# VectorE adds all channels of the input statistics; the joining stage's spreading matmuls take 128 rows

**Profile.** The page is one execution under the profiler, slowest core; times in us unless marked ns, Lnnn a source line. Parts: engine busy times, 40 slices in busy tenths (PEclk is TensorE's granted clock), DMA queues, the critical chain, the costliest instruction groups (busy, mean ns, idle before and its releaser), DMA issues. The chain is left out here.

```text
span 4662.2 us, 77329 instructions
## 1 busy us (share of the span) xinstructions
PE 4042.8 (87%) x26789; PEld 2986.0 (64%) x26789; DVE 3058.9 (66%) x4141; ACT 2906.6 (62%) x3737; POOL 1898.5 (41%) x999
## 2 busy tenths in 40 slices
PE   5775999999997999996888888789888997787878
PEld 2443888888886888881222222288877786676766
DVE  6886677777775233337888888799999992222222
ACT  4663777777775555554666767598999883222222
POOL 4653666666664555554777777500000000000000
PEclk9897999999998999995777777799999998898989
DMA  5554688898887999985777777499888887999999
GB/s 202 197 194 180 231 299 296 293 311 307 300 290 241 376 395 394 394 314 210 264 264 267 268 263 277 181 309 269 266 245 245 254 254 280 408 409 408 409 408 351
DMA packets 1104957, 1366.03 MB, mean 293 GB/s; under 512 B 24603, under 2 KB 962901, under 8 KB 1098677
## 3 DMA queue, kind: packets, MB, share of 16 engines
q1 hardware_dynamic: 1104820, 1364.24, 82.5%
HBM read 833.59 MB, written 530.55 MB: 293 GB/s over the span
## 5 line engine op out<-in xcount | busy, mean ns | idle before, releaser
L795 PE MATMUL mix_bank<-mix_pb,mix_pa 128*128 128x384 f16 x2304 | 768.0, 333 | 208.3 <-DMA mix_pa<-a_parts 207.8
L796 PE MATMUL mix_bank<-mix_pb,mix_pa 128*128 128x384 f16 x2304 | 765.9, 332 | 0.0
L797 PE MATMUL mix_bank<-mix_pb,mix_pa 128*128 128x384 f16 x2304 | 765.1, 332 | 0.0
L1342 DVE TENSOR_TENSOR sq_stage<-sqbank,sq_stage 128x512 f16<-128x512 f32 x576 | 669.1, 2657 | 43.8 <-ACT sq_stage L1319 43.1
L626 PE MATMUL zset<-const_rows,pj_rt 128*128 128x256 f16 x2304 | 628.6, 273 | 44.7 <-POOL pj_yl L605 44.7
L1334 DVE SCALAR_TENSOR_TENSOR sq_yl<-sq_x,st,sq_yh 128x512 f16<-128x512 f32 x288 | 623.7, 3145 | 15.3 <-ACT sq_yh L1309 15.2
L629 PE MATMUL zset<-wl,pj_yh 128*128 128x256 f16 x2304 | 628.6, 273 | 0.0
L628 PE MATMUL zset<-wh,pj_yh 128*128 128x256 f16 x2304 | 628.6, 273 | 0.0
L630 PE MATMUL zset<-wh,pj_yl 128*128 128x256 f16 x2304 | 628.5, 273 | 0.0
L1319 ACT ACTIVATE sq_stage<-sqbank 128x512 f16<-128x512 f32 x576 | 543.2, 1165 | 92.1 <-PE sqbank L1296 53.1
L680 DVE SCALAR_TENSOR_TENSOR zset<-zset,pj_sig 128x512 f32<-128x512 f32 x576 | 401.9, 699 | 267.6 <-ACT pj_sig L652 267.6
(11 more groups left out here) (223 smaller groups left out, 10177.1 us busy)
## 6 DMA issues: line engine op xcount, KB each, us to landing
mix_pb<-b_parts SPq DMA_DIRECT2D x128, 1152.0 KB, 11.2
mix_pa<-a_parts SPq DMA_DIRECT2D x128, 1152.0 KB, 12.8
x_rows<-in_x SPq DMA_DIRECT2D x24, 3072.0 KB, 13.9
r_rows<-r_full SPq DMA_DIRECT2D x24, 3072.0 KB, 18.5
a_parts<-pj_stage_a SPq DMA_DIRECT2D x72, 1024.0 KB, 5.0
b_parts<-pj_stage_b SPq DMA_DIRECT2D x72, 1024.0 KB, 8.0
ab_sum<-mix_o SPq DMA_DIRECT2D x128, 576.0 KB, 9.5
join_x<-in_x SPq DMA_DIRECT2D x96, 768.0 KB
```

Of the source, the lines that this page charges most:

```text
L795: pe.matmul(dst, lhsT=a_hi, rhs=b_hi, start=(kt == 0), stop=False)
L796: pe.matmul(dst, lhsT=a_hi, rhs=b_lo, start=False, stop=False)
L797: last = pe.matmul(dst, lhsT=a_lo, rhs=b_hi, start=False, stop=(kt == KT - 1))
L1342: dve.tensor_tensor(half_of(g, 1, m), bank_of(g, n), half_of(g, 0, m), ALU.subtract).then_inc(v_lo, 1)
```

**Timings so far.**

| what | value |
|---|---|
| median of 3 runs (lowest, highest) | 4654.02 us (4642.85, 4663.73) |
| the profiled execution: time, span | 4663.98 us, 4662.2 us |
| busy share of the span: TensorE, VectorE, ScalarE, GpSimd | 87%, 66%, 62%, 41% |
| mean granted TensorE clock | 0.911 |
| input statistics: first and last of 32 additions into S1 (L413) start at | 47.1 and 410.2 us |
| joining: first and last of 288 gate products (L1127) start at | 2144.4 and 2999.9 us |
| the zeroing of a 128x2048 f16 tile in VectorE (L366, 128x1024 as uint32) | 912 ns |
| VectorE's wait for the power (L407 behind L283), 31 times between 50 and 410 us | 20.5 us |
| TensorE's wait for the half values and for the gate product in the joining stage (L1023 behind L1095, L1127) | 86.3 and 174.3 us |

**Task.**

```python
x                                   # (1, 384, 384, 128), float32
# layer 0, on v = group_norm(x): 32 groups of 4 channels, mean and variance over all tokens
xn   = layernorm(v) * g1 + b1       # over the 128 channels of a token
a, b = sigmoid(a1) * a2, sigmoid(b1) * b2        # (a1, a2, b1, b2) = xn @ W_proj
ab   = einsum('bikc,bjkc->bijc', a, b)
x    = x + sigmoid(xn @ W_gate) * (layernorm(ab) @ W_ab)
# layer 1, on v = group_norm(x)
left, right = einsum('bikd,ed->bike', v, Wa) + ba, einsum('bkjd,ed->bkje', v, Wb) + bb
x    = x + v + einsum('bikd,bkjd->bijd', left, right)
```

**Change tried.** VectorE makes all channel additions of a group itself. Its order in a group becomes: the first addition for the next group, then (after the power) the shift, the other addition and the sums of the next group, the addition into S1, the next group's variance. Three one-column copies become one of three columns. GpSimd keeps only the power. In the joining stage `s_rows`, the `r1` and `r2` tiles and `ones2` get 128 rows; the rows that are not loaded are zero (in `s_rows`, `r1`, `r2`), so the matmuls read 128 rows. VectorE zeroes the twelve ring tiles at the start of the stage, and the loads of the stage wait for that.

```diff
--- before.py
+++ after.py
@@ -99,6 +99,7 @@
                 dve.wait_ge(loaded, 16 * 11)
                 step(dve.memset(p.ones[:, :], 1.0))
                 step(dve.memset(p.half_ones[:, :], 1.0 / 64))
+                step(dve.memset(p.s_rows[:, :], 0.0))
                 step(dve.memset(p.mean_mat[:, :], 1.0 / C))
                 step(dve.tensor_copy(p.ident16[:, :], p.ident[:, :]))
 
@@ -264,25 +265,11 @@
                 pool.memset(expo[:, 0:1], -0.5).then_inc(pool_step, 1)
                 pool.wait_ge(pool_step, 1)
 
-                def add_channels(i, k):
-
-                    g, c2 = XR * i + k, csum[k % 2]
-                    pool.wait_ge(xload[k], (i + 1) * (16 * GROUP))
-                    pool.wait_ge(s1_added, g + 1)
-                    pool.tensor_tensor(c2[:, :], channel(k, 0), channel(k, 1), ALU.add).then_inc(pool_step, 1)
-                    pool.wait_ge(pool_step, g + 2)
-                    pool.tensor_tensor(c2[:, :], c2[:, :], channel(k, 2), ALU.add).then_inc(csum_ready, 1)
-
                 def body(i, more):
                     for k in range(XR):
-                        if k + 1 < XR:
-                            add_channels(i, k + 1)
-                        elif more:
-                            add_channels(i + 1, 0)
                         pool.wait_ge(gvar, XR * i + k + 1)
                         pool.tensor_tensor(gst[k % 2][:, 3:4], gst[k % 2][:, 7:8], expo[:, 0:1], ALU.pow
                                            ).then_inc(s_ready, 1)
-                add_channels(0, 0)
                 with pool.Fori(0, BODIES - 1) as i:
                     body(i, True)
                 body(BODIES - 1, False)
@@ -367,14 +354,22 @@
                 dve.sem_inc(s1_added, 2)
                 dve.sem_inc(dve_sums, 1)
                 LOOP0 = 1
-                FIRST, SECOND = 4, 3
+                FIRST, SECOND = 4, 1
+                ADDS = GROUP - 2
+
+                def add_channel(i, k, n):
+
+                    g, h = XR * i + k, k % 2
+                    if n == 0:
+                        dve.wait_ge(xload[k], (i + 1) * (16 * GROUP))
+                        dve.wait_ge(s1_added, g + 1)
+                    before = channel(k, 0) if n == 0 else csum[h][:, :]
+                    dve.tensor_tensor(csum[h][:, :], before, channel(k, n + 1), ALU.add).then_inc(csum_ready, 1)
+                    dve.wait_ge(csum_ready, g * ADDS + (n + 1))
 
                 def sums(i, k):
 
-
                     g, h = XR * i + k, k % 2
-                    dve.wait_ge(xload[k], (i + 1) * (16 * GROUP))
-                    dve.wait_ge(csum_ready, g + 1)
                     dve.scalar_tensor_tensor(out=csum[h][:, :], in0=channel(k, GROUP - 1), scalar=1.0,
                                              in1=csum[h][:, :], op0=ALU.mult, op1=ALU.add,
                                              accum_out=part[h][:, 0:1]).then_inc(csum_full, 1)
@@ -400,29 +395,41 @@
                     link(g, 0, 4)(dve.tensor_scalar(gst[h][:, 5:6], gst[h][:, 0:1], -1.0, None, ALU.mult))
                     dve.tensor_scalar(gst[h][:, 7:8], gst[h][:, 7:8], 0.0, EPS, ALU.max, ALU.add).then_inc(gvar, 1)
 
-                def apply(i, k):
+                def shift(i, k):
 
                     g, h = XR * i + k, k % 2
                     dve.wait_ge(s_ready, g + 1)
                     dve.tensor_tensor(gst[h][:, 4:5], gst[h][:, 5:6], gst[h][:, 3:4], ALU.mult).then_inc(st_ready, 1)
                     dve.wait_ge(st_ready, g + 1)
-                    link(g, 1, 1)(dve.tensor_copy(all_st[:, 0, bass.ds(g, 1)], gst[h][:, 3:4]))
-                    link(g, 1, 2)(dve.tensor_copy(all_st[:, 1, bass.ds(g, 1)], gst[h][:, 4:5]))
-                    link(g, 1, 3)(dve.tensor_copy(all_st[:, 2, bass.ds(g, 1)], gst[h][:, 5:6]))
+                    link(g, 1, 1)(dve.tensor_copy(all_st[:, :, bass.ds(g, 1)].rearrange("p q g -> p (q g)"),
+                                                  gst[h][:, 3:6]))
+
+                def weighted(i, k):
+
+                    g, h = XR * i + k, k % 2
                     dve.wait_ge(csum_full, g + 1)
                     dve.scalar_tensor_tensor(out=S1[:, :], in0=csum[h][:, :], scalar=gst[h][:, 3:4],
                                              in1=S1[:, :], op0=ALU.mult, op1=ALU.add).then_inc(s1_added, 1)
                     dve.wait_ge(s1_added, g + 3)
 
                 def body(i, more):
+
                     for k in range(XR):
-                        apply(i, k)
-                        if k + 1 < XR:
-                            sums(i, k + 1)
-                            variance(i, k + 1)
-                        elif more:
-                            sums(i + 1, 0)
-                            variance(i + 1, 0)
+                        last = k == XR - 1
+                        at = (i + 1, 0) if last else (i, k + 1)
+                        exists = more or not last
+                        if exists:
+                            add_channel(*at, 0)
+                        shift(i, k)
+                        if exists:
+                            for n in range(1, ADDS):
+                                add_channel(*at, n)
+                            sums(*at)
+                        weighted(i, k)
+                        if exists:
+                            variance(*at)
+                for n in range(ADDS):
+                    add_channel(0, 0, n)
                 sums(0, 0)
                 variance(0, 0)
                 with dve.Fori(0, BODIES - 1) as i:
@@ -481,7 +488,7 @@
                 step(dve.tensor_copy(halves[:, 0, :], rstd[:, 0, :]))
                 step(dve.tensor_tensor(halves[:, 1, :], rstd[:, 0, :], halves[:, 0, :], ALU.subtract))
                 dve.sem_inc(halves_ready, 1)
-                step(dve.tensor_copy(p.s_rows[:, :], psH[0:4, :]))
+                step(dve.tensor_copy(p.s_rows[0:4, :], psH[0:4, :]))
 
 
 
@@ -905,8 +912,8 @@
         two = lambda n, s, d: [sb(f"{n}{k}", s, d) for k in range(2)]
         x = ring("x", [C, TOK], F32)
         ab = ring("ab", [C, TOK], F32)
-        r1 = ring("r1", [4, TOK], F16)
-        r2 = ring("r2", [2, TOK], F16)
+        r1 = ring("r1", [C, TOK], F16)
+        r2 = ring("r2", [C, TOK], F16)
         yn = two("yn", [C, TOK], F32)
         yh = two("yh", [C, TOK], F16)
         yl = two("yl", [C, TOK], F16)
@@ -918,7 +925,7 @@
         square = sb("square", [C, TOK], F32)
         sum_x1 = sb("sum_x1", [C, TILES], F32)
         sum_sq = sb("sum_sq", [C, TILES], F32)
-        ones2 = sb("ones2", [2, C], F16)
+        ones2 = sb("ones2", [C, C], F16)
         tot = sb("tot", [C, 8], F32)
         t_bc = sb("t_bc", [C, C], F32)
         kap = sb("kap", [C, C], F32)
@@ -937,6 +944,7 @@
         squared = p.sem("join_squared")
         stored = [p.sem(f"join_stored{k}") for k in range(2)]
         ones_set = p.sem("join_ones_set")
+        rows_zeroed = p.sem("join_rows_zeroed")
         tail = p.sem("join_tail_step")
         operand = p.sem("join_tail_operand")
         tail_prod = p.sem("join_tail_product")
@@ -978,7 +986,8 @@
                     sp.dma_start(x[k][:, :], xf[:, at]).then_inc(loaded[k], 16)
                     sp.dma_start(ab[k][:, :], abf[:, at]).then_inc(loaded[k], 16)
                     sp.dma_start(r1[k][0:3, :], r1f[:, at]).then_inc(loaded[k], 16)
-                    sp.dma_start(r2[k][:, :], r2f[:, at]).then_inc(loaded[k], 16)
+                    sp.dma_start(r2[k][0:2, :], r2f[:, at]).then_inc(loaded[k], 16)
+                sp.wait_ge(rows_zeroed, 1)
                 for k in range(RING):
                     load(k, k)
 
@@ -1007,7 +1016,7 @@
                         pe.wait_ge(loaded[k], (i + 1) * 64)
                     bank = 2 * ((NS * k + u) % 2)
                     pe.wait_ge(normed, t * (2 * NS) + (2 * u + NORM0 - 2))
-                    pe.matmul(psr[bank][:, :], lhsT=p.s_rows[0:3, :], rhs=r1[k][0:3, cut(u)],
+                    pe.matmul(psr[bank][:, :], lhsT=p.s_rows[:, :], rhs=r1[k][:, cut(u)],
                               start=True, stop=True).then_inc(spread, 1)
                     pe.matmul(psr[bank + 1][:, :], lhsT=ones2[:, :], rhs=r2[k][:, cut(u)],
                               start=True, stop=True).then_inc(spread, 1)
@@ -1099,6 +1108,10 @@
 
             @block.vector
             def _(dve):
+                for k in range(RING):
+                    dve.memset(r1[k][:, :], 0.0)
+                    last = dve.memset(r2[k][:, :], 0.0)
+                last.then_inc(rows_zeroed, 1)
                 dve.memset(ones2[:, :], 1.0).then_inc(ones_set, 1)
                 dve.sem_inc(normed, NORM0)
                 dve.sem_inc(mul, MUL0)
@@ -1405,7 +1418,7 @@
         p.vg, p.v2 = sb("vg", [C, 1], F32), sb("v2", [C, 1], F32)
         p.st0 = sb("st0", [C, 4], F32)
         p.st1 = sb("st1", [C, 2], F32)
-        p.s_rows = sb("s_rows", [4, C], F16)
+        p.s_rows = sb("s_rows", [C, C], F16)
         p.res_st = sb("res_st", [128, 2, C], F32)
```

**Outcome.** New time over old: 0.9537, so faster.

The kernel takes 4439.11 us (median of 4 runs, 4429.35 to 4445.35) where the kernel before takes 4653.74 us beside it (4642.85 to 4663.73). The ratio is 0.9537, 95% interval 0.9507 to 0.9568. The profiled execution took 4427.6 us of span against 4662.2, a difference of 234.6 us; the medians differ by 214.6. The profiled execution of the kernel before was the slowest of its four and that of the kernel after the fastest, which makes the 20 us between the two figures.

What follows compares the result with a forecast made beforehand. VectorE was taken to bound the statistics; in joining, TensorE in low-clock stretches and VectorE in the others. 4654 - 74 (statistics) - 60 (joining) + 8 (zeroing) = 4528 us, range 4475 to 4600.

Steps and rivals of the forecast that it cites:

- VectorE bounds the statistics and is held up by GpSimd: Input statistics: VectorE, busy about 9.7 of 11.7 us per group, sets the pace and is slowed beside GpSimd's additions.
- Gaps between dependent instructions and part of the wait for the power add some 1.4 us: Input statistics: time per group on top of VectorE's about 7.9 us busy, giving 9.3 us.
- the forecast of 9.3: Input statistics: expected us per group after the change, 2.4 less than 11.7.
- The term of 74 us: Input statistics: expected gain of the stage, 2.4 us per group over 31 groups.
- TensorE's work shrinks towards 8.4 us as its pauses vanish: Input statistics: TensorE's work per group falls from 9.2 us at clock 0.91 towards 8.4.
- The rows read hold the clock down in the joining stage: Joining stage, clock 0.65 then 0.77: full 128-row matmuls may bring it near the 0.91 seen elsewhere.
- a tile takes about 8.2 us, 0.8 less, over 95 tiles 76 us; I count 60: Joining stage: a tile falls from 9.0 to about 8.2 us; 60 of 76 us counted, the effect being inferred.
- Zeroing the tiles delays the first loads by 8 us: Start of the joining stage: zeroing twelve tiles, about 0.7 us each, costs 8 us.

**Why the prediction missed: the mechanisms were right, both gains were sized too small.**

The main cause of the measured outcome is twofold, and each half was shown alone. VectorE adding the channels itself, in the new order, with the joining stage left as it was, brings the kernel to 0.9765 of the time before; the joining stage's spreading matmuls reading 128 rows, with the statistics left as they were, bring it to 0.9785. Together 0.9537, or 214.6 us. The first half works because VectorE's instructions no longer wait beside GpSimd's additions (the square of a channel 3.76 us before, 1.35 after) and because its idle waits are fewer, 8.58 us per group instead of 11.71; the second because TensorE's granted clock rises from 0.77 to 0.93, 7.86 us per tile instead of 9.01. The forecast was 4528 us, 126 less, in a range of 4475 to 4600; the kernel takes 4439.11. Of the 89 us between them 27 are the statistics' (101 gained, not 74), 49 the joining stage's (109, not 60), and 17 stay open; the zeroing and the two unchanged stages beside it take back 4.

- **VectorE bounds the statistics and is held up by GpSimd: right.** The square of channel 3 fell from 3.76 to 1.35 us and all other passes to 1.36 to 1.41. With an extra addition on GpSimd that nobody reads or waits for, the group rose from 8.58 to 10.35 us, so it is working side by side that costs, and not a wait for results. Part of the gain, some 0.6 us per group by the timelines, belongs to the three copies that became one.
- **"Gaps between dependent instructions and part of the wait for the power add some 1.4 us": the step that failed in the statistics.** VectorE's busy time was forecast at 7.9 us per group and measured at 7.67 (233.44 of 261 us, at 8.58 us per group); the idle part was 0.9 us instead of 1.4. The order was undervalued. The addition into S1 hides the wait for the group mean (17.2 us over 30 groups with the additions on VectorE in the old order, 1.6 us in the kernel after), and a channel addition takes up some of the wait for the power (19.9 us of idle time over 30 groups, 11.3 after). With the old order alone put back a group took 9.68 us; the forecast of 9.3 lay near that kernel, not near this one. The term of 74 us measured 97 in the intervals (31 times 3.13) and 101 to the start of the next stage.
- **TensorE's work shrinks towards 8.4 us as its pauses vanish: right.** The clock went from 0.91 to 1.00 in this stage, TensorE's own work per group is 8.1 us (247.10 of 261 us), and it does not set the pace: VectorE waited for it once, for 1.6 us. At 95% busy it is close to doing so.
- **The rows read hold the clock down in the joining stage: right in kind.** Clock 0.65 and 0.77 before, 0.94 and 0.93 after, and back at 0.70 and 0.77 when only the rows read were put back. With one of the two spreading matmuls short, one in eight of all, it stayed at 0.93. With the change, TensorE's waits of 2 us and more no longer bring the lower clock: of those over 1.5 us, 30 of 33 did before and 1 of 53 does after. TensorE's busy share went the other way: 87% before at clock 0.77, 76% after at 0.93; part of that 87% is the low clock's own work, as the same matmul then lasts 0.63 us instead of 0.38. The Trainium skill, in TensorE: Matmul & The Clock Gate, section "What's actually happening", ties the clock to how busy TensorE has recently been. By busy time alone the kernel before, with pauses of the same length, should not have the lower clock; here the measurement decides, and how many rows the matmuls read counts beside it.
- **"a tile takes about 8.2 us, 0.8 less, over 95 tiles 76 us; I count 60": the step that failed in the joining stage, twice.** It took the clock of the statistics, 0.91, as the one to be reached. The clock came out at 0.93 and not 0.91, and with few low stretches left VectorE's 7.6 us of work are the tile: it is busy for 96% of the stage, 7.86 us per tile. Then a gain of 76 us by rows was cut to 60 because the effect was only inferred. Such doubt belongs in the range and the chances. The term measured 109 us.
- **Zeroing the tiles delays the first loads by 8 us: right, a little low.** Twelve fillings of 0.70 us, from 2023.12 to 2032.70 us, are on the path, and the first spreading matmul comes 9.5 us later relative to the first mixing.
- **The second projection was not in the forecast.** It is 36.8 us shorter in the profiled execution, with not a line changed. Of these, 20 us can be which executions were profiled, the slowest of four before and the fastest after. The stage took 861.5 us with the statistics changed alone, 846.4 with the joining stage changed alone, and 848.0, 858.9, 859.7 and 844.5 in four variants of the kernel after. Executions of the unchanged kernel differ by 27 us: 4628.31 to 4655.54. So I read most of it as scatter of this stage, which is not shown. The two kernels whose joining tiles have few rows have the two longest times, 871.4 and 861.5, so an effect of where the tiles lie is not excluded. Without this stage the differences of the stages sum to 198 us, 17 less than the medians' difference; the interval of the ratio allows 201 to 229, so scatter may not cover all of the 17, and their cause stays open.

**What to carry to other kernels.**

An engine's long mean duration may be a wait for its neighbour: compare one operation of the same shape where it starts before the neighbour's (1.36 us) and where the neighbour is already at work (3.57 us), and count the difference as gain before adding the moved work. When work is moved to the engine that bounds a stage, look for its waits of half a microsecond and lay independent pieces there; here that was a third of the stage's gain. Most of it came from the wait for TensorE's mean (17.2 us of idle time down to 1.6); the piece laid beside GpSimd's power held the power up and saved less (19.9 to 11.3). In a stage whose granted clock is low although TensorE is busy, look for matmuls that read few rows, and try padding them with zeroed rows, which here brought the clock from 0.77 to 0.93; the ceiling of the gain is the work of the next engine, not TensorE's own speed.

**What the runs showed of the hardware.**

- A one-column instruction of VectorE is held up as a wide one is: the column product took 1.75 us beside GpSimd's addition and 0.16 us without. The reverse holds too: GpSimd's power took 0.55 us alone and 1.39 us on average with VectorE's addition laid beside it.
- In the joining stage GpSimd works for 654 of 762 us, and VectorE's instructions with one operand in PSUM keep their 0.68 to 0.75 us through it; the one with both operands in SBUF varies from 1.76 to 3.85 us.
- For the granted clock rows of zeros are enough: with 125 or 126 of the 128 rows read being zero it rose from 0.77 to 0.93. A spreading matmul of 512 columns has the same median time, 0.38 us, at either number of rows.
- In the joining stage a wait of TensorE of 1.9 to 3.4 us was followed by the lower clock in 30 of 33 cases where one matmul in four read 2 or 3 rows, and in 1 of 53 where all read 128.
- The second projection's time moved between 834.6 and 871.4 us over eight kernels with the same code in that stage.
